# Inverse roots and sigmoids of a vision tower through Ln and Exp of one table set

## The chip, the cores and the metric

One core of a Trainium2 chip. The time is the device time of one execution in microseconds (us), the median of the runs; lower is better. The kernel is one launch: it loads the inputs from HBM, computes the whole tower and writes the output. Its engines are TensorE (PE; PEld is its weight load), VectorE (DVE), ScalarE (ACT), GpSimd (POOL) and SyncE (SP); each runs its own list of instructions in order and waits for others on semaphores.

## The reference

The input is 16 images of 64 channels and 64 x 64 pixels. A pooling attention makes 64 tokens of 64 channels per image; four blocks follow, each added to its input after a LayerNorm (without gain, eps 1e-5).

```python
h = tok(x)                                   # 8x8 windows, 8 heads: softmax attention of the mean query
h = h + attn(layernorm(h))                   # layernorm(x)*g+b, single-head attention with position bias,
                                             # projection, layernorm(out)*g+b
h = h + memory(layernorm(h))                 # product keys: two top-16, best 16 of 256 sums, softmax; gathers 16 rows
                                             # of key and value tables for each of 8 heads, causal attention
h = h + diff(layernorm(h))                   # softmax1 - lam*softmax2 per head pair;
                                             # out = (out-mu)*rsqrt(var+eps)*gamma+beta, times (1-lambda_init),
                                             # times sigmoid(x @ Wg + bg), projection
h = h + ffn(layernorm(h))                    # router; y = gelu(x @ w1 + b1) @ w2 + b2 for the best 31 of 64 tokens
```

gelu is the tanh form, which equals z * sigmoid(2 * 0.79788 * (z + 0.044715 z^3)).

## The kernel before

Two images are one pair: 128 tokens on the 128 partitions, so there are eight pairs. A pair passes through four parts, which the kernel writes as Python generators, one for each engine. `front` has the pooling, the first attention and the queries of the product keys; `search` the two top-16 searches, which end in 128 row numbers per token (`idx_stage`) and their weights; GpSimd's `gather` then fetches the rows, one indirect DMA of 128 rows for each of the 128 columns of row numbers, from the two tables laid side by side in HBM; `rows` sums them with their weights on TensorE in eight chunks of 16; `back` has the attention over the sums, the differential attention and the feed-forward, and stores the result.

The parts of neighbouring pairs run interleaved: `in_turns` takes from each generator up to its next `yield`, in rotation, so that the order on each engine is written out by hand. In the loop an iteration i holds front(i+2), search(i+1), back(i-1) and rows(i), and `ROWS_AT` says at which turns a chunk of rows is taken. The first pair's front and search run alone, with the search in two halves of four heads, so that gathers can begin after the first half; at the end back(6) runs beside rows(7), and back(7) alone. GpSimd has a loop of its own: for each pair it waits for the row numbers (`s_idx`), copies them to `idx_live`, and issues the 128 gathers; before each chunk of 16 it waits until TensorE has summed the chunk of the pair before in the same place (`s_gu`).

The steps that the change touches:

- `deviation(k)` in ScalarE's `front` (lines 810 to 812), four times per pair, and lines 901 and 939 in `back`: ScalarE makes sqrt(var + eps) of a 128x1 tile by one Sqrt whose bias operand is the tile `eps`. VectorE's `normalize` (lines 976 to 984) has made mean and variance before it, waits for it, takes the reciprocal in line 983 and normalizes in line 984.
- line 933, the same for the eight heads of the differential attention (128x8); VectorE takes its reciprocal in line 1260 and multiplies with it in line 1261.
- line 916, Exp of minus the gates (128x256, `g3`); VectorE adds 1 and takes the reciprocal in lines 1257 and 1258, between line 1255 (the product with gamma) and line 1260.
- line 947, Exp for the gelu's sigmoid (128x256, `z1b`); VectorE adds 1 and takes the reciprocal in lines 1289 and 1290 and multiplies in line 1291. Lines 1285 to 1287 (the router's column) stand ahead of them.
- `preload(func)` (lines 780 to 782): an activation of the 128x1 tile `eps` into a scratch tile, put where ScalarE is to load a table before it is needed. It is called once at the start and, in the parts that run alone (`alone=True`), eight times: four in front(0) and four in back(7).

Sqrt and Exp belong to different table sets, and a load (ACT_TABLE_LOAD) is put automatically ahead of each activation whose set is not the loaded one.

VectorE's steps follow each other by a semaphore: `step(ins)` counts the instruction up on a semaphore and waits for it, and the number of such steps in a part is a constant at the end of the file (`FRONT_STEPS`, `BACK_STEPS`).

Of the kernel before, what the change touches and what calls it, by code (L numbers as in the profile page):

```python
# [21 lines left out]
ALU = mybir.AluOpType  # L22
ACT = mybir.ActivationFunctionType
AX = mybir.AxisListType

P = 128
# [9 lines left out]
D3 = 32  # L36
HID = 256
KEEP = N // 2 - 1
EPS = 1e-5
NEG = -1e30  # L40
# [10 lines left out]
GELU_C = 2.0 * 0.7978845608028654  # L51
# [57 lines left out]
def vit_tower_kernel(nc, a, out):  # L109
    pairs = a["xw"].shape[0] // P  # L110
    with ExitStack() as ctx:
        def sb(name, shape, dt=F32):
            return ctx.enter_context(nc.sbuf_tensor(name, shape, dt))

        def sem(name):
            return ctx.enter_context(nc.semaphore(name))
# [13 lines left out]
        pos20, pos50, head_off, eps = part("pos20"), part("pos50"), part("head_off"), part("eps")  # L130
# [44 lines left out]
        mv_f = sb("mv_f", [P, 2])  # L175
        std_f = sb("std_f", [P, 1])
# [62 lines left out]
        mv_b = sb("mv_b", [P, 2])  # L239
        std_b = sb("std_b", [P, 8])  # L240
# [4 lines left out]
        g3 = sb("g3", [P, 256])  # L245
# [3 lines left out]
        table_seed = sb("table_seed", [P, 1])  # L249
# [9 lines left out]
        mean3 = sb("mean3", [P, 8])  # L259
        o3T = v3  # L260
        z1 = q3T
        z1b = g3
# [42 lines left out]
        s_varf = sem("front_variances")  # L305
        s_stdf = sem("front_deviations")
# [57 lines left out]
        s_varb = sem("back_variances")  # L364
        s_stdb = sem("back_deviations")
# [7 lines left out]
        s_g3x = sem("diff_gates_exps")  # L373
# [13 lines left out]
        s_gx = sem("gelu_exps")  # L387
# [388 lines left out]
        def _(eng):  # L776
# [3 lines left out]
            def preload(func):  # L780

                eng.activation(table_seed[:, :], eps[:, :], func)

            def front(p, alone=False):
# [16 lines left out]
                if alone:  # L801
                    preload(ACT.Sqrt)
# [7 lines left out]
                def deviation(k):  # L810
                    eng.wait_ge(s_varf, 4 * p + k)
                    eng.activation(std_f[:, :], mv_f[:, 1:2], ACT.Sqrt, bias=eps[:, :]).then_inc(s_stdf, 1)
# [4 lines left out]
                if alone:  # L817
                    preload(ACT.Exp)
# [13 lines left out]
                if alone:  # L832
                    preload(ACT.Sqrt)
# [4 lines left out]
                if alone:  # L838
                    preload(ACT.Exp)
# [35 lines left out]
            def back(p, alone=False):  # L875
# [21 lines left out]
                if alone:  # L897
                    preload(ACT.Sqrt)
                yield
                eng.wait_ge(s_varb, 3 * p + 1)  # L900
                eng.activation(std_b[:, 0:1], mv_b[:, 1:2], ACT.Sqrt, bias=eps[:, :]).then_inc(s_stdb, 1)
# [3 lines left out]
                if alone:  # L905
                    preload(ACT.Exp)
# [8 lines left out]
                eng.wait_ge(s_g3e, p + 1)  # L915
                eng.activation(g3[:, :], g3[:, :], ACT.Exp, scale=-1.0).then_inc(s_g3x, 1)
# [12 lines left out]
                if alone:  # L929
                    preload(ACT.Sqrt)  # L930
                yield
                eng.wait_ge(s_varb, 3 * p + 2)
                eng.activation(std_b[:, :], mean3[:, :], ACT.Sqrt, bias=eps[:, :], scale=1.0 / D3).then_inc(s_stdb, 1)
# [5 lines left out]
                eng.activation(std_b[:, 0:1], mv_b[:, 1:2], ACT.Sqrt, bias=eps[:, :]).then_inc(s_stdb, 1)  # L939
# [3 lines left out]
                if alone:  # L943
                    preload(ACT.Exp)
# [13 lines left out]
            preload(ACT.Exp)  # L958
            in_turns(front(0, alone=True))
# [11 lines left out]
            in_turns(back(pairs - 1, alone=True))  # L971
# [3 lines left out]
        def _(eng):  # L975
            def normalize(step, p, k, n, o, i, stats, mv, std, s_var, s_std):

                step(eng.bn_stats(stats[:, :], i), apart=True)
                eng.bn_aggr(mv[:, :], stats[:, :]).then_inc(s_var, 1)
                yield  # L980
                eng.wait_ge(s_var, n * p + k)
                eng.wait_ge(s_std, n * p + k)
                step(eng.reciprocal(std[:, 0:1], std[:, 0:1]))
                return eng.tensor_scalar(o, i, mv[:, 0:1], std[:, 0:1], ALU.subtract, ALU.mult)
# [211 lines left out]
            def back(p):  # L1196
# [92 lines left out]
                step(eng.tensor_scalar(z1b[:, :], z1b[:, :], 1.0, None, ALU.add))  # L1289
                step(eng.reciprocal(z1b[:, :], z1b[:, :]))  # L1290
# [73 lines left out]
FRONT_STEPS = 29  # L1364
SEARCH_STEPS = 33
FIRST_STEPS = 24
BACK_STEPS = 39
# [98 lines left out]
```

## Time and profile before

| what | value |
|---|---|
| runs | 1491.22, 1495.5, 1496.24 us; median 1495.5 |
| profiled execution, its span | 1495.97 us, 1494.2 us |
| busy: PE, DVE, ACT, POOL | 49%, 49%, 24%, 67% of the span |
| reciprocals of 128x256, lines 1258 and 1290 | 8 of 1754 ns, 8 of 1753 ns |
| gathers | 1024, 999.1 us busy |

Times in the rows are microseconds from the start of the span unless they are marked ns or stand in a column of means. A row of the timeline has start, length, engine, line, operation, output<-inputs with shapes, and in brackets how long the engine was idle before it and what it waited for; an arrow names the releaser. The `x` behind a shape is a count of instructions. "issue" is idle time in which the engine waited for nothing that the profile shows. The matmul clock that the throttle granted was 0.572 of full speed as a mean over the span.

### The profile page before, as it was taken

How to read it: one execution, taken by the hardware profiler on the slowest of the kernel's cores; microseconds unless marked ns; L12 is line 12 of the kernel's file. 1: busy time of each engine (PE TensorE's matmuls, PEld its weight loads, DVE VectorE, ACT ScalarE, POOL GpSimd, SP SyncE). 2: the span in 40 equal slices, each digit the busy share in tenths (PEclk: the TensorE clock that was granted, in tenths of full speed). 3: DMA queues.
4: the chain of work that ended last, by engine and by line, in shares of the span. 5: the costliest groups of instructions: out<-in, count | busy, mean ns of one | idle time of the engine just before them, and what ended most of it. 6: DMA issues, size and time to landing. Idle time of an engine off the chain costs nothing. (4 is left out here: it accounts for less than half of the span.)

```text
span 1494.2 us, 16407 instructions
## 1 busy us (share of the span) xinstructions
PE 726.9 (49%) x4952; PEld 527.2 (35%) x4952; DVE 728.5 (49%) x2969; ACT 353.0 (24%) x998; POOL 1001.9 (67%) x1037
## 2 busy tenths in 40 slices
PE   4512731866657753576256651675236212622253
PEld 3401520646345542364235431544123102421132
DVE  3276266268569664565357554656236500222015
ACT  2200210223433330234013420343024100400032
POOL 0017777777777777777777777777777777777710
PEclk9555555556665655556556555666555555555555
DMA  5201411231411411141113211111111111111100
GB/s 208 113 6 51 166 52 49 87 129 51 163 51 51 162 51 55 51 161 52 54 50 118 96 52 52 51 49 53 53 52 51 51 54 51 53 53 53 53 9 1
DMA packets 37884, 105.33 MB, mean 70 GB/s; under 512 B 17968, under 2 KB 17968, under 8 KB 34480
## 3 DMA queue, kind: packets, MB, share of 16 engines
q0 software_dynamic: 32768, 67.17, 15.6%
q1 hardware_dynamic: 3456, 33.56, 5.6%
q10 hardware_dynamic: 1584, 3.82, 0.7%
q14 instruction: 57, 0.47, 0.1%
q8 instruction: 19, 0.31, 0.1%
HBM read 104.22 MB, written 0.26 MB: 70 GB/s over the span
## 5 line engine op out<-in xcount | busy, mean ns | idle before, releaser
L462 POOL DMA_INDIRECT gath<-in_table,idx_live x1024 | 999.1, 976 | 317.2 <-issue 307.2
L608 PE MATMUL sums<-gath,w_live 128*32 128x128 f32 x2048 | 129.6, 402 | 404.5 <-DMA gath<-in_table,idx_live 404.5
L608 PEld LDWEIGHTS sums<-gath,w_live 128*32 128x32 f32 x2048 | 73.4, 153 | 451.7 <-DMA gath<-in_table,idx_live 416.2
L1207 DVE TENSOR_REDUCE max<-back 128x4 f32<-128x512 f32 x16 | 10.9, 690 | 209.4 <-PE back L651 209.0
L520 PE MATMUL front<-probT_a,xT 128*128 128x32 f32 x512 | 94.8, 363 | 0.0
L520 PEld LDWEIGHTS front<-probT_a,xT 128*128 128x128 f32 x512 | 94.3, 290 | 0.9 <-issue 0.9
L454 POOL COPY idx_live<-idx_stage 128x64 uint32<-128x64 uint32 x2 | 0.5, 240 | 104.8 <-DVE idx_stage L1134 104.8
L778 ACT ACTIVATE k_exp<-back 64x512 f32<-64x512 f32 x16 | 8.6, 584 | 238.6 <-PE back L639 238.6
L920 ACT ACTIVATE sp<-back,max 128x128 f32<-128x128 f32 x128 | 44.9, 391 | 24.9 <-DVE max L1230 24.8
L660 PE MATMUL back<-packed,sp 128*128 128x128 f32 x64 | 16.3, 430 | 59.6 <-DVE sp L1213 59.6
L995 DVE TENSOR_REDUCE qsum<-xw 128x32 f32<-128x2048 f32 x16 | 35.9, 2280 | 16.9 <-issue 13.8
L591 PE MATMUL front<-packed,fidx 64*64 64x64 f32 x64 | 5.8, 323 | 76.7 <-DVE fexp L1124 76.7
L1029 DVE TENSOR_TENSOR q_exp<-front,packed 128x512 f32<-128x512 f32 x16 | 11.1, 692 | 64.8 <-PE front L527 64.8
L705 PE MATMUL back<-k_exp,q3T 128*128 128x512 f32 x64 | 41.1, 729 | 0.0
L1118 DVE TENSOR_REDUCE fidx<-sims 128x16 f32<-128x800 f32 (+1 forms) x42 | 39.1, 930 | 1.4
L1115 DVE TENSOR_TENSOR sims<-pos,packed 128x800 f32<-128x800 f32 (+1 forms) x42 | 39.0, 929 | 0.9
L1004 DVE TENSOR_SCALAR qp<-front,packed 128x64 f32<-128x64 f32 x8 | 2.3, 284 | 73.7 <-PE front L486 73.7
L1230 DVE TENSOR_REDUCE max<-back 128x4 f32<-128x512 f32 x32 | 22.1, 692 | 32.4 <-PE back L705 32.4
L778 ACT ACTIVATE prob_a<-sums 128x512 f32<-128x512 f32 x16 | 9.5, 591 | 109.7 <-PE sums L608 109.7
L651 PE MATMUL back<-kv,k_exp 64*128 64x128 f32 x128 | 35.0, 428 | 0.0
L778 ACT ACTIVATE sp<-back 128x512 f32<-128x512 f32 x32 | 18.2, 596 | 70.0 <-PE back L660 38.4
L660 PEld LDWEIGHTS back<-packed,sp 128*128 128x128 f32 x64 | 11.7, 218 | 62.9 <-DVE sp L1213 62.3
(277 smaller groups left out, 1816.5 us busy)
## 6 DMA issues: line engine op xcount, KB each, us to landing
xw<-in_xw SPq DMA_DIRECT2D x16, 1024.0 KB, 6.6
xT<-in_xT SPq DMA_DIRECT2D x8, 2048.0 KB, 14.3
gath<-in_table,idx_live POOLq DMA_INDIRECT x1024
packed<-in_packed ACTq DMA_DIRECT2D x1, 1665.5 KB, 19.9
packed<-in_packed ACTq DMA_DIRECT2D x1, 1320.5 KB, 11.5
packed<-in_packed ACTq DMA_DIRECT2D x1, 490.0 KB, 6.3
out_h<-out_sb ACTq DMA_DIRECT2D x8, 32.0 KB
```

The lines of the kernel that those rows point to most:

```text
L462: eng.indirect_dma_start(gath[:, t, :], None, a["table"], bass.IndirectOffsetOnAxis(idx_live[:, side, t:t + 1], axis=0))\
L520: ins = eng.matmul(FB[2 + u // 512][:, u % 512:u % 512 + 32], xT[:, gw, q * P:(q + 1) * P], probT_a[:, u:u + 32], start=True, stop=True)
L608: ins = eng.matmul(sums[g:g + 32, c % 4 * P:(c % 4 + 1) * P], w_live[:, lo:lo + 32], gath[:, t, :], start=(t % 4 == 0), stop=(t % 4 == 3))
L651: ins = eng.matmul(BB[1 + n][:, h % 4 * P:(h % 4 + 1) * P], qc[:, h * P:(h + 1) * P], kv[0:C, :, h], start=False, stop=(h % 4 == 3))
L660: ins = eng.transpose(BB[1 + h // 4][:, h % 4 * P:(h % 4 + 1) * P], s2[:, h * P:(h + 1) * P], ident[:, :])
L705: eng.matmul(BB[n % 3][:, :], q3T[:, m * P:(m + 1) * P], k_exp[:, m, half * 4:half * 4 + 4, :], start=False, stop=True).then_inc(s_s3, 1)
L778: eng.activation(o, i, ACT.Copy, scale=scale).then_inc(s, 1)
L920: ins = eng.activation(s3[:, h, :], BB[h // 4 % 3][:, h % 4 * P:(h % 4 + 1) * P], ACT.Exp, bias=max3[:, h:h + 1], accum_out=sum3[:, h:h + 1])
L995: ins = eng.tensor_reduce(qsum[:, n * 32:(n + 1) * 32], xw[:, n * 2048:(n + 1) * 2048].rearrange("p (w x) -> p w x", w=32), AX.X, ALU.add)
L1115: step(eng.tensor_tensor(o, bc(pos[:, h:h + n, j:j + 8], [nc_], [3]), bc(places_of[:, :], [n, 8], [1, 2]), ALU.is_equal))
L1118: step(eng.tensor_reduce(fidx[:, :].rearrange("p (h j) -> p h j", h=NH)[:, h:h + n, j:j + 8], o, AX.X, ALU.add))
L1230: eng.tensor_reduce(max3[:, 4 * n:4 * n + 4], BB[n % 3][:, :].rearrange("p (h x) -> p h x", h=4), AX.X, ALU.max, negate=True).then_inc(s_m ...
```

## The change

Every Sqrt followed by a reciprocal becomes exp(-0.5 * ln(var + eps)) on ScalarE, and every 1 / (1 + exp(-z)) becomes exp(-ln(1 + exp(-z))) on ScalarE. Between the passes, which work in place, ScalarE waits for its own semaphore. VectorE's additions and reciprocals for them go, and its step counts with them. All automatic table loads and the preloads are replaced with one load, written by hand, of the set that holds Ln, Exp and Copy. Four semaphores are new.

```diff
@@ constants
+LN_EXP_COPY = 6
@@ ScalarE, front
-            def preload(func):
-
-                eng.activation(table_seed[:, :], eps[:, :], func)
-
-            def front(p, alone=False):
+            def front(p):
...
-                if alone:
-                    preload(ACT.Sqrt)
...
                 def deviation(k):
                     eng.wait_ge(s_varf, 4 * p + k)
-                    eng.activation(std_f[:, :], mv_f[:, 1:2], ACT.Sqrt, bias=eps[:, :]).then_inc(s_stdf, 1)
+                    eng.activation(std_f[:, :], mv_f[:, 1:2], ACT.Ln, bias=eps[:, :]).then_inc(s_lnf, 1)
+                    eng.wait_ge(s_lnf, 4 * p + k)
+                    eng.activation(std_f[:, :], std_f[:, :], ACT.Exp, scale=-0.5).then_inc(s_stdf, 1)
@@ ScalarE, back
                 eng.wait_ge(s_varb, 3 * p + 1)
-                eng.activation(std_b[:, 0:1], mv_b[:, 1:2], ACT.Sqrt, bias=eps[:, :]).then_inc(s_stdb, 1)
+                eng.activation(std_b[:, 0:1], mv_b[:, 1:2], ACT.Ln, bias=eps[:, :]).then_inc(s_lnb, 1)
+                eng.wait_ge(s_lnb, 3 * p + 1)
+                eng.activation(std_b[:, 0:1], std_b[:, 0:1], ACT.Exp, scale=-0.5).then_inc(s_stdb, 1)
...
                 eng.wait_ge(s_g3e, p + 1)
+                eng.activation(g3[:, :], g3[:, :], ACT.Exp, scale=-1.0).then_inc(s_g3l, 1)
+                eng.wait_ge(s_g3l, 2 * p + 1)
+                eng.activation(g3[:, :], g3[:, :], ACT.Ln, bias=1.0).then_inc(s_g3l, 1)
+                eng.wait_ge(s_g3l, 2 * p + 2)
                 eng.activation(g3[:, :], g3[:, :], ACT.Exp, scale=-1.0).then_inc(s_g3x, 1)
...
                 eng.wait_ge(s_varb, 3 * p + 2)
-                eng.activation(std_b[:, :], mean3[:, :], ACT.Sqrt, bias=eps[:, :], scale=1.0 / D3).then_inc(s_stdb, 1)
+                eng.activation(std_b[:, :], mean3[:, :], ACT.Ln, bias=eps[:, :], scale=1.0 / D3).then_inc(s_lnb, 1)
+                eng.wait_ge(s_lnb, 3 * p + 2)
+                eng.activation(std_b[:, :], std_b[:, :], ACT.Exp, scale=-0.5).then_inc(s_stdb, 1)
...
                 eng.wait_ge(s_ge, p + 1)
-                eng.activation(z1b[:, :], z1b[:, :], ACT.Exp, scale=-GELU_C).then_inc(s_gx, 1)
+                eng.activation(z1b[:, :], z1b[:, :], ACT.Exp, scale=-GELU_C).then_inc(s_gxl, 1)
+                eng.wait_ge(s_gxl, 2 * p + 1)
+                eng.activation(z1b[:, :], z1b[:, :], ACT.Ln, bias=1.0).then_inc(s_gxl, 1)
+                eng.wait_ge(s_gxl, 2 * p + 2)
+                eng.activation(z1b[:, :], z1b[:, :], ACT.Exp, scale=-1.0).then_inc(s_gx, 1)
...
             eng.wait_ge(s_cf, 16)
-            preload(ACT.Exp)
-            in_turns(front(0, alone=True))
+
+            eng.add_instruction(mybir.InstLoadActFuncSet(name=nc.get_next_instruction_name(),
+                                                         act_func_set_id=LN_EXP_COPY, ins=[], outs=[]))
+            in_turns(front(0))
@@ VectorE, normalize
                 eng.wait_ge(s_std, n * p + k)
-                step(eng.reciprocal(std[:, 0:1], std[:, 0:1]))
                 return eng.tensor_scalar(o, i, mv[:, 0:1], std[:, 0:1], ALU.subtract, ALU.mult)
@@ VectorE, back
                 eng.wait_ge(s_g3x, p + 1)
-                step(eng.tensor_scalar(g3[:, :], g3[:, :], 1.0, None, ALU.add))
-                step(eng.reciprocal(g3[:, :], g3[:, :]))
                 eng.wait_ge(s_stdb, 3 * p + 2)
-                step(eng.reciprocal(std_b[:, :], std_b[:, :]))
...
                 eng.wait_ge(s_gx, p + 1)
-                step(eng.tensor_scalar(z1b[:, :], z1b[:, :], 1.0, None, ALU.add))
-                step(eng.reciprocal(z1b[:, :], z1b[:, :]))
                 eng.tensor_tensor(z1[:, :], z1[:, :], z1b[:, :], ALU.mult).then_inc(s_gl, 1)
@@ step counts
-FRONT_STEPS = 29
+FRONT_STEPS = 25
...
-BACK_STEPS = 39
+BACK_STEPS = 32
```

## Rows read from the trace of the kernel before

**Rows 1.** Waits of GpSimd: who waited for whom, total us, times, longest us.
```profile
POOL gath L462 <- issue: 307.2, 1008, 0.3
POOL idx_live L454 <- DVE idx_stage L1134: 104.8, 1, 104.8
```

**Rows 2.** Busy us by stretch (from:to, length; engines with counts; clock, DMA, GB/s).
```profile
0.00:106.47 106.47, 44.00 (x207) 32.94 (x207) 47.35 (x204) 18.71 (x46) 0.44 (x5) 0.66 0.28 113
...
272.81:439.19 166.38, 108.96 (x690) 82.35 (x690) 103.50 (x413) 56.49 (x157) 126.81 (x129) 0.61 0.30 102
...
1099.91:1264.08 164.17, 55.30 (x420) 37.84 (x420) 61.12 (x232) 27.45 (x84) 124.64 (x130) 0.52 0.18 52
...
1425.86:1494.20 68.34, 33.70 (x144) 23.27 (x144) 26.30 (x67) 24.45 (x82) 0.00 (x0) 0.57 0.00 1
```

**Rows 3.** Lines 1134 and 447: duration ns min/median/max, first and last start.
```profile
L1134 DVE CAST idx_stage<-front x9: 225/291/292, 104.9 to 1191.9; 128x128 uint32<-128x128 f32 x7, 128x64 uint32<-128x64 f32 x2
L447 POOL COPY idx_live<-idx_stage x7: 294/305/345, 271.7 to 1263.0; 128x128 uint32<-128x128 uint32 x7
```

**Rows 4.** Line 462: durations as in rows 3, then its group (busy us, mean ns).
```profile
L462 POOL DMA_INDIRECT gath<-in_table,idx_live x1024: 940/944/1872, 106.5 to 1423.3; - x171
...
L462 POOL DMA_INDIRECT gath<-in_table,idx_live x1024 | 999.1, 976 | 317.2 <-issue 307.2
```

**Rows 5.** Timeline of GpSimd: two gathers.
```profile
386.11 1.65 POOL L462 DMA_INDIRECT gath<-in_table,idx_live  x1 [0.30 <-issue]
...
417.71 0.97 POOL L462 DMA_INDIRECT gath<-in_table,idx_live  x1 [0.30 <-issue]
```

**Rows 6.** Timeline of VectorE beside these two gathers.
```profile
385.96 0.99 DVE L1117 TENSOR_TENSOR sims<-sims,sims_b 128x800 f32<-128x800 f32 x1
...
417.89 0.29 DVE L1257 TENSOR_SCALAR g<-g 128x256 f32<-128x256 f32 x1
```

**Rows 7.** Timeline of ScalarE in the prologue.
```profile
20.06 0.60 ACT L778 ACTIVATE qk<-front 128x512 f32<-128x512 f32 x1 [12.76 <-PE front L490]
...
56.07 0.29 ACT L812 ACTIVATE std_f<-mv_f,packed 128x1 f32<-128x1 f32 x1 [7.49 <-DVE mv_f L979]
...
71.08 1.28 ACT L782 ACT_TABLE_LOAD   x1
72.37 0.20 ACT L782 ACTIVATE table_seed<-packed 128x1 f32<-128x1 f32 x1
72.48 0.25 ACT L778 ACTIVATE xcT<-front 64x128 f32<-64x128 f32 x1
```

**Rows 8.** Timeline of VectorE in the prologue, the first norm.
```profile
56.47 0.16 DVE L983 RECIPROCAL std_f<-std_f 128x1 f32<-128x1 f32 x1 [0.43 <-ACT std_f L812]
56.67 0.32 DVE L984 TENSOR_SCALAR xn_f<-h_f,mv_f,std_f 128x64 f32<-128x64 f32 x1
```

**Rows 9.** Timeline of TensorE in the prologue, the transpose of line 563.
```profile
71.82 0.39 PE L563 MATMUL front<-packed,xn_f 128*64 128x128 f32 x1 [4.17 <-DVE xn_f L984]
```

**Rows 10.** Timeline of ScalarE in the last pair's back half.
```profile
1453.10 0.48 ACT L916 ACTIVATE g<-g 128x256 f32<-128x256 f32 x1
1456.48 0.37 ACT L920 ACTIVATE sp<-back,max 128x128 f32<-128x128 f32 x1 [2.90 <-DVE max L1230]
...
1473.12 0.30 ACT L933 ACTIVATE std_b<-mean,packed 128x8 f32<-128x8 f32 x1 [4.20 <-DVE mean L1252]
...
1486.29 0.42 ACT L947 ACTIVATE g<-g 128x256 f32<-128x256 f32 x1 [2.44 <-DVE g L1282]
```

**Rows 11.** Timeline of VectorE there: the products behind the two reciprocals.
```profile
1475.80 0.42 DVE L1261 TENSOR_TENSOR o<-o,std_b 128x256 f32<-128x256 f32 x1
...
1489.31 0.43 DVE L1291 TENSOR_TENSOR q3T<-q3T,g 128x256 f32<-128x256 f32 x1
```

**Rows 12.** Groups of ScalarE by line, the table loads: count, busy us, mean ns.
```profile
L812 ACT ACT_TABLE_LOAD x14 | 18.0, 1283 | 0.2
...
L856 ACT ACT_TABLE_LOAD x1 | 1.3, 1283 | 0.0
```

More of the change, by code:

```diff
@@ L248, in vit_tower_kernel @@
         sums_sb = prob_a[:, 0:512]
-        table_seed = sb("table_seed", [P, 1])
         s3 = sp2[:, :].rearrange("p (h x) -> p h x", x=P)
@@ L305, in vit_tower_kernel @@
         s_varf = sem("front_variances")
+        s_lnf = sem("front_logarithms")
         s_stdf = sem("front_deviations")
@@ L364, in vit_tower_kernel @@
         s_varb = sem("back_variances")
+        s_lnb = sem("back_logarithms")
         s_stdb = sem("back_deviations")
@@ L372, in vit_tower_kernel @@
         s_g3e = sem("diff_gates_in")
-        s_g3x = sem("diff_gates_exps")
+        s_g3l = sem("diff_gates_logarithms")
+        s_g3x = sem("diff_gates_ready")
         s_s3 = sem("diff_scores")
@@ L386, in vit_tower_kernel @@
         s_ge = sem("gelu_arguments")
-        s_gx = sem("gelu_exps")
+        s_gxl = sem("gelu_logarithms")
+        s_gx = sem("gelu_factors")
         s_gl = sem("gelu_done")
@@ L816, in front @@
                 deviation(2)
-                if alone:
-                    preload(ACT.Exp)
                 yield
@@ L831, in front @@
                 copy(o1T[:, :], FB[3][0:C, 0:P], s_o1c)
-                if alone:
-                    preload(ACT.Sqrt)
                 yield
@@ L837, in front @@
                 deviation(4)
-                if alone:
-                    preload(ACT.Exp)
                 yield
@@ L873, in rows, with back @@
                 copy_turned(p, 0)
-            def back(p, alone=False):
+            def back(p):
                 eng.wait_ge(s_qb, p + 1)
@@ L896, in back @@
                 copy(o2T[:, :], BB[0][:, :], s_o2c)
-                if alone:
-                    preload(ACT.Sqrt)
                 yield
                 eng.wait_ge(s_varb, 3 * p + 1)
-                eng.activation(std_b[:, 0:1], mv_b[:, 1:2], ACT.Sqrt, bias=eps[:, :]).then_inc(s_stdb, 1)
+                eng.activation(std_b[:, 0:1], mv_b[:, 1:2], ACT.Ln, bias=eps[:, :]).then_inc(s_lnb, 1)
+                eng.wait_ge(s_lnb, 3 * p + 1)
+                eng.activation(std_b[:, 0:1], std_b[:, 0:1], ACT.Exp, scale=-0.5).then_inc(s_stdb, 1)
                 yield
@@ L904, in back @@
                 copy(xbT[:, :], BB[2][0:C, 0:P], s_xbtc)
-                if alone:
-                    preload(ACT.Exp)
                 yield
@@ L928, in back @@
                     copy(a3T[:, n * 512:(n + 1) * 512], BB[1 + n][:, :], s_a3tc)
-                if alone:
-                    preload(ACT.Sqrt)
                 yield
                 eng.wait_ge(s_varb, 3 * p + 2)
-                eng.activation(std_b[:, :], mean3[:, :], ACT.Sqrt, bias=eps[:, :], scale=1.0 / D3).then_inc(s_stdb, 1)
+                eng.activation(std_b[:, :], mean3[:, :], ACT.Ln, bias=eps[:, :], scale=1.0 / D3).then_inc(s_lnb, 1)
+                eng.wait_ge(s_lnb, 3 * p + 2)
+                eng.activation(std_b[:, :], std_b[:, :], ACT.Exp, scale=-0.5).then_inc(s_stdb, 1)
                 yield
@@ L938, in back @@
                 eng.wait_ge(s_varb, 3 * p + 3)
-                eng.activation(std_b[:, 0:1], mv_b[:, 1:2], ACT.Sqrt, bias=eps[:, :]).then_inc(s_stdb, 1)
+                eng.activation(std_b[:, 0:1], mv_b[:, 1:2], ACT.Ln, bias=eps[:, :]).then_inc(s_lnb, 1)
+                eng.wait_ge(s_lnb, 3 * p + 3)
+                eng.activation(std_b[:, 0:1], std_b[:, 0:1], ACT.Exp, scale=-0.5).then_inc(s_stdb, 1)
                 yield
@@ L942, in back @@
                 copy(xbT[:, :], BB[0][0:C, 0:P], s_xbtc)
-                if alone:
-                    preload(ACT.Exp)
                 yield
                 eng.wait_ge(s_ge, p + 1)
-                eng.activation(z1b[:, :], z1b[:, :], ACT.Exp, scale=-GELU_C).then_inc(s_gx, 1)
+                eng.activation(z1b[:, :], z1b[:, :], ACT.Exp, scale=-GELU_C).then_inc(s_gxl, 1)
[3 more added lines that the diff above has]
+                eng.activation(z1b[:, :], z1b[:, :], ACT.Exp, scale=-1.0).then_inc(s_gx, 1)
                 yield
@@ L957, in _ @@
             eng.wait_ge(s_cf, 16)
-            preload(ACT.Exp)
-            in_turns(front(0, alone=True))
+            eng.add_instruction(mybir.InstLoadActFuncSet(name=nc.get_next_instruction_name(),
+                                                         act_func_set_id=LN_EXP_COPY, ins=[], outs=[]))
+            in_turns(front(0))
             in_turns(search(0, 0))
@@ L970, in _ @@
             in_turns(back(pairs - 2), rows(pairs - 1))
-            in_turns(back(pairs - 1, alone=True))
+            in_turns(back(pairs - 1))
             eng.wait_ge(s_st, 16 * (pairs + 1))
```

## The prediction

> **What bounds the kernel now.** I read the waits of GpSimd first. The reader is to see that each of the 1008 gathers that follows another was held up by 0.3 us of issue alone, and that the only long wait is the 104.8 us ahead of the first gather [rows 1]. So once the row indices of the first four heads are there, GpSimd issues 1024 gathers end to end, and the kernel has three stretches. Busy time by stretch gives their sizes [rows 2]: 106.47 us of prologue (front and half a search of the first pair), then the gathers, then 68.34 us from the landing of the last rows to the end, in which the last pair's back half runs alone. The seven full pairs between take from 164.17 to 166.38 us each; from 106.47 to 1264.08 that is 1157.61 us together. Whatever ScalarE and VectorE save between the first gather and the last landing shortens nothing by itself. That they are not close to holding GpSimd up is in the index tile: its last write is at 1191.9, GpSimd takes it at 1263.0, 71 us later [rows 3].
>
> What the other engines can do to that stretch is stretch a gather. The median gather is 944 ns, the mean 976, the longest 1872 [rows 4]; (976 - 944) x 1024 = 32.8 us of the run are stretch. The gather at 386.11 shows how: it began while VectorE's product of two SBUF tiles (line 1117, 385.96 to 386.95) was running, and ended at 387.76, 0.81 us behind the end of that product, instead of at 387.05 [rows 5, 6]. Which gathers are caught depends on where these products fall in a grid of 944 ns plus 0.3 us.
>
> **The change part by part.** All of it touches ScalarE and VectorE; no DMA, no matmul and no wait of GpSimd moves.
>
> *Six LayerNorm deviations per pair* (four in front, two in back). Today: Sqrt with the eps operand starts 56.07 and takes 0.29, the reciprocal starts at 56.47 (0.16 long), the normalization at 56.67: 0.60 from Sqrt to normalization [rows 7, 8]. After: Ln with the same operands, 0.29; a wait of ScalarE on its own semaphore, w; Exp of 128x1 without a bias tile, for which the nearest row is the seed activation, 0.20 [rows 7]; and 0.11 from ScalarE's end to VectorE's start (56.36 to 56.47). That is 0.60 + w. ScalarE has no such own wait in the trace; VectorE's own wait behind the reciprocal is 0.04 (56.63 to 56.67), the wait across engines 0.11. I take 0.04, since it is the same kind of wait. So each norm gets 0.04 slower, at worst 0.20 (Exp at 0.29, w at 0.11), at best 0 (no gap). On the path stand four in the prologue (+0.16) and two in the last back (+0.08). Behind the waiting Ln stands, where a part runs alone, only the copy of the turned tile, which needs the norm anyway.
>
> *The preloads.* Eight table loads with their seed activations go from the two stretches where a part runs alone, and the first load moves behind the wait for the constants; its cover is the 12.76 us for which ScalarE then waits for TensorE, up to 20.06 [rows 7]. All but one lie in the shadow of TensorE or VectorE: ScalarE still waits 7.49 us ahead of the first Sqrt [rows 7] and 4.20 and 2.44 ahead of lines 933 and 947 [rows 10]. The one: load at 71.08, seed at 72.37, copy of the turned input at 72.48 [rows 7], while the transpose that it copies ended at 71.82 + 0.39 = 72.21 [rows 9]. With a gap of 0.04 the copy would start at 72.25, 0.23 earlier; with 0.11, 0.16 earlier. I take 0.23. Prologue: 0.16 - 0.23 = -0.07, from -0.23 to +0.64.
>
> The Trainium skill (ScalarE: Activation LUTs, section What ACT_TABLE_LOAD costs) puts a drain of about 1380 ns behind each load, 2.66 us in all. By that the copy would have waited until 71.08 + 2.66 = 73.74 and this step would be worth about 1.5, the whole sum -4.8; it ran at 72.48, and from load to seed there are 1.29 us, so the row decides.
>
> *The deviation of the differential attention* (128x8, last back). Today the Sqrt starts at 1473.12 [rows 10]; VectorE adds 1 to the gates, inverts them (128x256, 1754 ns by the table of the page above) and then the deviations, and comes to the product of line 1261 at 1475.80 [rows 11]: 2.68. The two gate steps leave VectorE, so it is bound by ScalarE: 0.30 + 0.04 + 0.21 + 0.11 = 0.66. Gain 2.02; with both slower prices (0.30 and 0.11) 0.82, gain 1.86; without a gap 0.62, gain 2.06. (0.21 is the seed's 0.20 for eight columns.) What is late next is this pair of passes itself; VectorE's product with gamma runs beside it.
>
> *The gates* get two more passes on ScalarE. They start at 1453.10; 0.48 + 0.04 + 0.51 + 0.04 + 0.42 ends near 1454.6, and ScalarE's next work, the scores' Exp of line 920, waits for VectorE until 1456.48 [rows 10]. Cost nothing; without that cover 1.0. (0.51 is Ln's: 0.42 as line 947's Exp of the same shape, and 0.29 - 0.20 = 0.09 for the bias tile, by the difference of Sqrt and seed in [rows 7].)
>
> *The GELU factor.* Today Exp starts at 1486.29 [rows 10] and the product of line 1291 at 1489.31 [rows 11], 3.02 later, with the addition and the other 1754 ns reciprocal between. After: 0.42 + 0.04 + 0.51 + 0.04 + 0.42 + 0.11 = 1.54. Gain 1.48; with Ln at 0.42 and no gaps 1.37, gain 1.65; with three passes of 0.48, the 0.09 and waits of 0.11, 1.86 in all, gain 1.16. Everything behind line 1291 moves with it.
>
> *The loops.* 75 table loads of 1.283 us go, L812 with 14 and L856 with 1 the first and last of eleven groups [rows 12], 96 us of ScalarE in all, and per pair eleven activations come and eleven steps of VectorE go. All of it lies beside the gathers: 0 from the cover, unless the products fall elsewhere in the grid. Bounds of that from [rows 2]: seven pairs like the shortest, 7 x 164.17 - 1157.61 = -8.4; like the longest, 7 x 166.38 - 1157.61 = +7.0. I take 0, as nothing in the rows says which way.
>
> The two removed additions (lines 1257, 1289) could hold gathers too: if each of the 14 in seven pairs cost one its 0.29, 4.1 us more would go, to 1488.1. But at 417.89 line 1257 runs beside a gather that began at 417.71 and took 0.97 [rows 5, 6]: at most 0.03 is lost there, 0.4 in 14. That such a one-input operation between SBUF tiles shuts GpSimd out for its whole length if it starts first is a rule of the Trainium skill (SBUF — State Buffer, section Who interferes with whom); here the gather began first, and the trace shows no place where the rule's other case would cost anything.
>
> **Sum.** -0.07 - 2.02 - 1.48 + 0.08 = -3.5, at the bounds -3.9 and -2.0. The profiled execution took 1495.97, of which 1494.20 is its span and 1.77 lies around it; that gives 1492.5. The median of the three runs is 0.5 lower, 1495.5, so I write 1492.2, between 1492.5 and the 1492.0 that the median gives. The three runs lie 5 us apart, more than the sum.
>
> **The rivals.** One: the stretch of the gathers shrinks. For it: the last of the seven pairs already takes 164.17 [rows 2]. Against: products such as line 1117's [rows 6] are untouched. All seven pairs at 164.17 give 1492.2 - 8.4 = 1483.8; from a shrinkage of 1.2 on it is faster by more than 0.3% (4.5 us, about what a measurement of this kernel can tell from no change).
>
> Two, the other side: the stretch grows. VectorE's work after the removed steps moves up by some 2 us in each pair, and a product that today begins just behind a gather's start begins just ahead of the next. All pairs at 166.38 give 1492.2 + 7.0 = 1499.2, and from 3.3 us of growth on the kernel is slower than its median. Against: it takes the worst pair seven times.
>
> Three: the two passes cost what the reciprocals did, by longer waits or a slower Ln, and the ends gain nothing: 1495.5. Against: even the slow bounds leave 2.0.
>
> Four: ScalarE's loads did pace the loop and their 96 us show in part. Against it: GpSimd's waits of 0.3. All of it would give 1396.
>
> **How the numbers follow.** Forecast, with the stretch between 1.2 less and 3.3 more: 0.53, range 1491.0 to 1495.5. Rival one beyond 1.2: 0.34, and 0.01 for the lock by removed additions. Rival two: 0.08, of which 0.05 still lies within 0.3%. Three: 0.03. Four: 0.01. Faster: 0.34 + 0.01 + 0.01 = 0.36. Within 0.3%: 0.53 + 0.05 + 0.03 = 0.61. Slower: 0.03. The range of 1486 to 1497 leaves out the far ends of rivals one and two and all of four, some 0.15.
>
> **What would show it.** After: one table load; first gather near 106.4; last landing to end near 64.9 instead of 68.34; line 1261's product 0.66 behind the start of its Ln, and line 1291's 1.54 behind its Exp; seven pairs at about 1158 and a mean gather near 976. A shorter norm than 0.60, or an own wait of ScalarE above 0.11, makes a term wrong; a mean gather off by more than 3 ns (3.3 us over 1024) makes the time wrong whatever the ends do; a wait of GpSimd above 1 us between gathers breaks the reading of the bound.

## The result and the profile after

Nine runs of the kernel after gave a median of 1488.07 us (1486.95 to 1493.09), nine of the kernel before 1492.93 (1491.22 to 1496.24). The ratio is 0.9969, its 95% interval 0.9956 to 0.9982: 4.6 us less, between 2.7 and 6.6. It is faster; whether by more than the 0.3% named in the prediction, the interval doesn't tell (4.5 us lie inside it). The profiled execution took 1493.09, the slowest of its nine, and its span of 1491.3 is 2.9 shorter than the one before.

The page's busy times and ScalarE's one load group of after:

```profile
PE 724.5 (49%) x4952; PEld 522.7 (35%) x4952; DVE 687.6 (46%) x2881; ACT 281.7 (19%) x1003; POOL 1002.7 (67%) x1037
```

```profile
L959 ACT ACT_TABLE_LOAD x1 | 1.3, 1283 | 7.2 <-DMA packed<-in_packed 7.2
```

ScalarE's and VectorE's work shrank, the many loads of [rows 12] became one, and GpSimd's work stayed. Its waits and its gathers in the run after (columns as in [rows 1, 4]):

```profile
POOL gath L466 <- issue: 307.3, 1008, 0.3
POOL idx_live L458 <- DVE idx_stage L1135: 103.7, 1, 103.7
```

```profile
L466 POOL DMA_INDIRECT gath<-in_table,idx_live x1024 | 999.9, 976 | 317.3 <-issue 307.3
```

This is the picture of [rows 1, 4]: gathers end to end, 976 ns each. The gain must lie in the ends. Busy time by stretch of after, cut at the same events as [rows 2]:

```profile
0.00:105.31 105.31, 43.00 (x207) 32.32 (x207) 46.77 (x200) 13.51 (x41) 0.44 (x5) 0.69 0.28 114
1263.51:1425.66 162.15, 51.98 (x404) 34.58 (x404) 23.49 (x64) 22.96 (x85) 121.82 (x128) 0.54 0.19 52
1425.66:1491.30 65.64, 34.56 (x144) 24.04 (x144) 21.66 (x60) 20.72 (x81) 0.00 (x0) 0.55 0.00 1
```

The end stretch went from 68.34 [rows 2] to 65.64, the prologue from 106.47 to 105.31. From the first gather to the last pair's start it took 1263.51 - 105.31 = 1158.20, where 1157.61 stood before; the last pair took 0.4 more.

Inside the end stretch of after, the deviation of the differential attention (timeline of ScalarE and VectorE):

```profile
1473.83 0.30 ACT L927 ACTIVATE std_b<-mean,packed 128x8 f32<-128x8 f32 x1 [5.71 <-DVE mean L1253]
1474.16 0.21 ACT L929 ACTIVATE std_b<-std_b 128x8 f32<-128x8 f32 x1
1474.50 0.42 DVE L1259 TENSOR_TENSOR o<-o,std_b 128x256 f32<-128x256 f32 x1 [0.38 <-ACT std_b L929]
```

and the GELU factor:

```profile
1485.02 0.42 ACT L943 ACTIVATE g<-g 128x256 f32<-128x256 f32 x1 [3.95 <-DVE g L1280]
1485.47 0.42 ACT L945 ACTIVATE g<-g 128x256 f32<-128x256 f32 x1
1485.92 0.42 ACT L947 ACTIVATE g<-g 128x256 f32<-128x256 f32 x1
...
1486.43 0.42 DVE L1287 TENSOR_TENSOR q3T<-q3T,g 128x256 f32<-128x256 f32 x1 [0.54 <-ACT g L947]
```

From the first pass to VectorE's product are 0.67 and 1.41 us, where [rows 10, 11] had 2.68 and 3.02. VectorE now waits for the second and third pass by name. That is 2.01 + 1.61 = 3.62 off the path. Only 2.70 of it shows in this one execution, because TensorE gave some back. The memory's output projection and TensorE's stretch around it (from:to, length, busy us with count, granted clock, DMA share, GB/s), before and then after:

```profile
1443.12 1.10 PE L677 MATMUL back<-packed,o2T 128*128 128x64 f32 x8 [0.70 <-ACT o2T L778]
...
1443.00:1444.20 1.20, 1.08 (x8) 1.00 0.00 0
```

```profile
1442.93 1.97 PE L681 MATMUL back<-packed,o2T 128*128 128x64 f32 x8 [0.70 <-ACT o2T L782]
...
1442.90:1444.90 2.00, 1.97 (x8) 0.50 0.00 0
```

The same eight matmuls took 0.87 longer, at a granted clock of 0.50 (1.2 GHz) where the run before had 1.00 (2.4 GHz). Without that the end would be 3.57 shorter. The change doesn't set the level: the repeat below had 1.97 there, the run with four more products cut 1.10.

### The profile page after: what moved, and what is told of

Its sections match the earlier page's. It is cut to its first block, busy times and chain, and to the rows that moved or that the text cites. A ratio compares the mean times of both kernels' runs of the same rounds, so it can differ in the third digit from the quotient of the medians.

```text
span 1491.3 us, 16266 instructions
## 1 busy us (share of the span) xinstructions
PE 724.5 (49%) x4952; PEld 522.7 (35%) x4952; DVE 687.6 (46%) x2881; ACT 281.7 (19%) x1003; POOL 1002.7 (67%) x1037
## 4 chain that ended last, share of the span: by engine, by line
POOL 66%; issue 22%; PE 5%; DVE 3%; DMA 2%; ACT 2%; POOLq 0%; DVEq 0%; SPq 0%
POOL gath L466 66%; PE front L524 1%; DMA gath<-in_table,idx_live 1%; DMA xw<-in_xw 1%; ACT sp L916 0%; PE back L655 0%; PE front L494 0%; PE front L507 0%; PE front L580 0%; PE back L720 0%; PE front L531 0%; PE front L497 0%; DVE gath L1118 0%; DVE fidx L1119 0%; ACT sp L880 0%
## 5 line engine op out<-in xcount | busy, mean ns | idle before, releaser
L709 PE MATMUL back<-k_exp,q3T 128*128 128x512 f32 x64 | 44.2, 780 | 0.0
L595 PEld LDWEIGHTS front<-packed,fidx 64*64 64x64 f32 x64 | 4.3, 211 | 80.0 <-issue 80.0
```

The source lines that it names most:

```text
L709: eng.matmul(BB[n % 3][:, :], q3T[:, m * P:(m + 1) * P], k_exp[:, m, half * 4:half * 4 + 4, :], start=False, stop=True).then_inc(s_s3, 1)
```

## Experiments

Theory: the gain is the two sigmoids of the last pair, and nothing that ScalarE or VectorE saves beside the gathers counts, unless it changes how long a gather takes. Rivals: the loads or the loop have a share; the passes cost more or less than charged.

**The kernel after, again**, with the next three on one chip.

> The changed kernel once more, as the yardstick of the three beside it. Theory (the two ends pay: two reciprocals of 128x256 and one of 128x8 that left VectorE's path in the last back half, the loop pays nothing): 0.997 of the kernel before, some 1488 to 1489 us. Rival (the loop pays too, through fewer stretched gathers): the same time, but a mean gather below 976 ns where the time is at its median.

1489.23 (nine runs), before 1493.57 (20 runs), ratio 0.9969 [0.9956, 0.9983]: the same. Its mean gather was 974 ns, below the 976 that the rival named. The rival falls all the same: in the run below with the sigmoids back on VectorE beside the gathers the mean is 974 too.

**Automatic loads.** Only the load by hand is left out, so that a load goes ahead of each change between Ln and Exp again:

```diff
-            eng.add_instruction(mybir.InstLoadActFuncSet(name=nc.get_next_instruction_name(),
-                                                         act_func_set_id=LN_EXP_COPY, ins=[], outs=[]))
```

> The changed kernel without the load written by hand, so that loads are placed automatically: one ahead of each Ln and one ahead of the Exp behind it, 22 for each pair, some 177 in all, 226 us of ScalarE. Theory: in the loop they lie beside the gathers and cost nothing; first gather to last landing stays within 2 us. At the ends: prologue 4 x 1.29 (the load between Ln and Exp) + 0.28 (the load ahead of the second norm's Ln, 1.00 us of idle there) = 5.4 later; last back half 3 x 1.29 for the three deviations, 2.58 for the gelu, about 0.6 for the gates (their passes would end at 1457.9 where the scores' Exp starts at 1457.3) = 7.0. Sum +12.5, about 1500.5 us, 1.005 of before. Rival (loads pace the loop as well): seven pairs with 28 us more of ScalarE each, up to 198 us more. Rival by the drain of the Trainium skill (ScalarE: Activation LUTs, section What ACT_TABLE_LOAD costs), 2.66 us for each switch: about +26 at the ends, 1514 us.

1501.64 (six runs), ratio 1.0051 [1.0034, 1.0067]: 12.4 above the repeat. The profile has 145 loads, 18 in each pair and one more, where 177 were expected. In its last back half (timeline of ScalarE):

```profile
1477.11 0.30 ACT L927 ACTIVATE std_b<-mean,packed 128x8 f32<-128x8 f32 x1 [4.41 <-DVE mean L1250]
1477.42 1.28 ACT L929 ACT_TABLE_LOAD   x1
1478.72 0.21 ACT L929 ACTIVATE std_b<-std_b 128x8 f32<-128x8 f32 x1
```

A load between two passes costs 1.30 from its start to the next operation. The first gather started at 108.2, where the repeat had 102.9, and from the last gather's start to the end were 75.7 instead of 68.1: 5.3 and 7.6 at the two ends. Between first and last gather lay 1315.8, in the repeat 1315.6. The 126 loads beside the gathers (seven pairs of 18) cost nothing. The Trainium skill (ScalarE: Activation LUTs, section What ACT_TABLE_LOAD costs) puts about 1283 ns for the load and about 1380 ns of drain behind it; the first agrees with 1.28, the second shows in none of these rows.

**Sigmoids back on VectorE**, norms and load as in after (the gates' edit; `z1b` has the same):

```diff
-                eng.activation(g3[:, :], g3[:, :], ACT.Exp, scale=-1.0).then_inc(s_g3l, 1)
-                eng.wait_ge(s_g3l, 2 * p + 1)
-                eng.activation(g3[:, :], g3[:, :], ACT.Ln, bias=1.0).then_inc(s_g3l, 1)
-                eng.wait_ge(s_g3l, 2 * p + 2)
                 eng.activation(g3[:, :], g3[:, :], ACT.Exp, scale=-1.0).then_inc(s_g3x, 1)
...
+                step(eng.tensor_scalar(g3[:, :], g3[:, :], 1.0, None, ALU.add))
+                step(eng.reciprocal(g3[:, :], g3[:, :]))
```

> The changed kernel with both sigmoids' addition and reciprocal back on VectorE in all pairs (one load by hand, norms by Ln and Exp as in the changed kernel). Theory: line 1259's product starts 1.77 later in the last back half (0.33 + 1.79 behind the product with gamma instead of 0.38) and the gelu's product 1.61 later; +3.4, some 1491.5 us, 0.999 of before; loop unchanged. Rival (the gain is the 75 table loads that went): stays at 1488, 0.997.

1492.92 (12 runs), ratio 0.9989 [0.9976, 1.0002]: 3.7 of the 4.3 between the medians of before and the repeat are gone. Its ScalarE and VectorE show what came back on the path (timeline, last back half):

```profile
1471.36 0.30 ACT L923 ACTIVATE std_b<-mean,packed 128x8 f32<-128x8 f32 x1 [5.72 <-DVE mean L1245]
1471.69 0.21 ACT L925 ACTIVATE std_b<-std_b 128x8 f32<-128x8 f32 x1
...
1471.69 0.29 DVE L1250 TENSOR_SCALAR g<-g 128x256 f32<-128x256 f32 x1
1472.01 1.75 DVE L1251 RECIPROCAL g<-g 128x256 f32<-128x256 f32 x1
1473.80 0.43 DVE L1253 TENSOR_TENSOR o<-o,std_b 128x256 f32<-128x256 f32 x1
```

The deviation's second pass ended at 1471.90, but the product waited for the reciprocal until 1473.80. From the first pass to the product are 2.44 us, 1.77 more than after; for the GELU factor it is 3.02 (1484.33 to 1487.35), 1.61 more. Both are as expected.

**Sigmoids on VectorE except in the last pair**:

```diff
-            def back(p):
+            def back(p, last=False):
...
+                if last:
+                    eng.wait_ge(s_g3x, p + 1)
+                    eng.wait_ge(s_stdb, 3 * p + 2)
+                else:
+                    eng.wait_ge(s_g3x, p + 1)
+                    step(eng.tensor_scalar(g3[:, :], g3[:, :], 1.0, None, ALU.add))
+                    step(eng.reciprocal(g3[:, :], g3[:, :]))
+                    eng.wait_ge(s_stdb, 3 * p + 2)
```

> The sigmoids' addition and reciprocal on VectorE in the first seven pairs, by Ln and Exp on ScalarE in the last pair alone. Theory (only the last pair's count): the time of the changed kernel, 0.997, 1488 to 1489 us. Rival (VectorE's relief in the loop shortens the gathers' stretch by the 1.1 us that the measured gain has over my 3.5): 1489 to 1490, and a mean gather 1 ns longer.

1487.9 (six runs), ratio 0.996 [0.9944, 0.9975]: as after. Seven of eight pairs of the sigmoid edit are worth nothing that shows; the mean gather is 974 ns. It is the medians that tell this, not one execution: from the last gather's start to the end this run's profile has 70.0 and the repeat's 68.1, with the same code there. Two products of the scores took 1.91, then 1.62 us here where the repeat had 1.11 and 1.02; TensorE's granted clock over that stretch was 0.50 here and 0.76 in the repeat.

**What does stretch a gather.** The prediction left the loop at 0 because it couldn't say where VectorE's products would fall in the grid of gathers. The traces give the rule. From the repeat, VectorE and then GpSimd:

```profile
236.67 0.99 DVE L1116 TENSOR_TENSOR sims<-pos,packed 128x800 f32<-128x800 f32 x1
```

```profile
235.71 0.94 POOL L466 DMA_INDIRECT gath<-in_table,idx_live  x1 [0.30 <-issue]
236.96 1.52 POOL L466 DMA_INDIRECT gath<-in_table,idx_live  x1 [0.30 <-issue]
```

The second gather began 0.29 into a VectorE operation on two SBUF tiles and ended at 238.48, 0.82 behind that operation's end, as in [rows 5, 6]. And from the run with the sigmoids on VectorE except in the last pair, VectorE and GpSimd:

```profile
413.18 1.75 DVE L1269 RECIPROCAL g<-g 128x256 f32<-128x256 f32 x1
```

```profile
413.33 0.94 POOL L466 DMA_INDIRECT gath<-in_table,idx_live  x1 [0.30 <-issue]
414.58 0.94 POOL L466 DMA_INDIRECT gath<-in_table,idx_live  x1 [0.30 <-issue]
```

Two gathers began under a reciprocal and took their normal 0.94. In the run before, 14 gathers began under one of the reciprocals of 128x256 and one under a removed addition, and none took more than 0.95; so what the change took from VectorE had not stretched a gather there. (An addition can: in the run with the sigmoids back, three gathers that began 0.12 or 0.13 into one took 0.98 and ended 0.81 or 0.82 behind it. That is 0.04 each.) It is not the operation's name: in the run before, 12 gathers began under products that also have two inputs, but one of them in PSUM (`front` or `back`), early enough to be held by the 0.82; they took 0.94 or 0.95. Of 80 that began early enough under products of two SBUF tiles, 72 ended within 0.03 of the 0.82. Seven of the other eight began in the first 0.02 us of the product and took 0.94 to 0.96; in the repeat one that began 0.05 into its product still took 0.94. The Trainium skill (SBUF — State Buffer, section Who interferes with whom) says that a VectorE instruction with two SBUF inputs contends with a GpSimd instruction that reads SBUF, and one with a single input doesn't outside its two-port modes; the rows of the product and of the reciprocal agree. Two runs test it on the lookups of the search. The first leaves them out:

```diff
+                    if part is None:
+                        at8 = 0 if j == 0 else 8
+                        step(eng.tensor_copy(fidx[:, :].rearrange("p (h j) -> p h j", h=NH)[:, h:h + n, j:j + 8],
+                                             rows_of[:, h:h + n, at8:at8 + 8]))
+                        yield
+                        continue
```

> The kernel after, without the comparison and the product of VectorE that look up the picked rows in the search of the pairs behind the first (two operations in each of six lookups; a copy of eight candidate rows stands in their place, so GpSimd fetches valid rows that are not the picked ones). Worked out from the traces before and after: a gather that starts while a VectorE operation on two SBUF tiles runs ends 0.82 us behind the end of that operation, and these two lines held the gathers up by 15.8 and 1.4 us in the run after. Theory one (two SBUF inputs on VectorE stretch a gather): 17 us go, 1489.2 - 17 = 1472, mean gather 976 - 17 = 959 ns, ratio to the kernel before about 0.986. Rival (the stretch belongs to the gathers' own transfers, and VectorE only happens to be running): 1489, mean gather 974 to 976, ratio 0.997.

1472.07 (four runs), ratio 0.9864 [0.9842, 0.9886].

```profile
L466 POOL DMA_INDIRECT gath<-in_table,idx_live x1024 | 979.1, 956 | 317.1 <-issue 306.8 <-POOL idx_live L451 5.3 <-DMA gath<-in_table,idx_live 1.8
```

That is the gathers' group of this run. The mean fell from the repeat's 974 to 956 ns, 18 us over 1024. This kernel fetches other rows than the picked ones, so that alone doesn't settle it. The second run cuts each of the two operations in four and leaves nothing out (the product is cut like the comparison shown):

```diff
-                    step(eng.tensor_tensor(o, bc(pos[:, h:h + n, j:j + 8], [nc_], [3]),
-                                           bc(places_of[:, :], [n, 8], [1, 2]), ALU.is_equal))
...
+                    for h0, h1, j0, j1 in cuts:
+                        ins = eng.tensor_tensor(o[:, h0:h1, j0:j1, :],
+                                                bc(pos[:, h + h0:h + h1, j + j0:j + j1], [nc_], [3]),
+                                                bc(places_of[:, :], [h1 - h0, j1 - j0], [1, 2]), ALU.is_equal)
+                    step(ins)
```

> The kernel after, with these comparisons and products each cut into four operations of a quarter of the elements, back to back, in the pairs behind the first; nothing is left out. If a waiting gather is let in at the end of the operation that runs (theory one), it waits for a quarter of 0.8 to 1.0 us at the most: 14 to 17 us go, 1472 to 1475, mean gather 960 to 963 ns, ratio 0.986 to 0.988, although VectorE gets 36 instructions more in each pair. If operations that follow each other without a wait hold it out like one long one (rival), nothing goes and the longer row adds up to 5: 1489 to 1494, mean 976 or more. The rival of the run without lookups gives 1489 here too.

1475.22 (five runs), ratio 0.9886 [0.9868, 0.9904], mean gather 957 ns. VectorE and GpSimd of this run:

```profile
236.85 1.20 DVE L1121 TENSOR_TENSOR sims<-pos,packed 128x200 f32<-128x200 f32 x4
```

```profile
237.35 0.97 POOL L466 DMA_INDIRECT gath<-in_table,idx_live  x1 [0.30 <-issue]
```

The gather began half a microsecond into the row of four and ended after 0.97; held to 0.82 behind the whole row, it would have taken 1.52. It is let in at the end of the piece that runs, though VectorE pauses nowhere. So the stretch belongs to these operations. VectorE has 36 instructions more in a pair, and the kernel is 1.1% faster than before.

**Four more products alike**: the spread of the queries and of the weights in four pieces, the products with a reciprocal as four operations with a scalar per partition.

```diff
-                    pv = prob_a[:, n * 512:(n + 1) * 512].rearrange("p (u x) -> p u x", u=4)
-                    eng.tensor_tensor(pv, pv, bc(sum_a[:, 4 * n:4 * n + 4], [P], [2]), ALU.mult).then_inc(s_pa, 1)
+                    for g in range(4 * n, 4 * n + 4):
+                        pv = prob_a[:, g * P:(g + 1) * P]
+                        ins = eng.tensor_scalar(pv, pv, sum_a[:, g:g + 1], None, ALU.mult)
+                    ins.then_inc(s_pa, 1)
```

> As the one with the cut lookups, and four more products of two SBUF tiles changed alike: the spread of the pool's queries and the spread of the weights in four pieces, the two products with a reciprocal as four operations with a scalar per partition. In the run after these four held the gathers up by 5.1, 1.6, 1.6 and 1.0 us. Theory one: 6 to 9 us less than with the cut lookups alone, 1464 to 1468, mean gather 953 to 957 ns; the prologue pays up to 1 of that back, as these lines stand on its path too. Rival (held out like one long one): 1489 to 1495.

1471.65 (five runs), ratio 0.9864 [0.9846, 0.9881], mean gather 954 ns; like the version before it, it is faster than both kernels. The expected 1464 to 1468 was too much: from 957 to 954 ns are 3 us, not 6 to 9, and the interval overlaps that of the cut lookups, so a gain over those is not shown. Part of the miss is in the traces: with the lookups already cut, the four products held the gathers that began under them up by 7.3 us, not by the 9.2 of the run after, and in pieces they still cost 1.9.

**TensorE's start.** First gathers began at 106.5 (before), 105.3 (after) and 102.9 (repeat). TensorE in the prologue of after, then of the repeat:

```profile
21.66 3.41 PE L497 MATMUL front<-packed,q_exp 128*128 128x1 f32 x16
25.45 1.94 PE L507 MATMUL front<-xw,qk 128*32 128x128 f32 x32
```

```profile
21.51 2.15 PE L497 MATMUL front<-packed,q_exp 128*128 128x1 f32 x16
23.82 1.08 PE L507 MATMUL front<-xw,qk 128*32 128x128 f32 x32
```

The same code, and matmuls 1.8 times as long, though the record of the granted clock has 1.00 from 21 to 28 us in both. The theory was that TensorE's idle start decides, so the next run gives it work ahead:

```diff
             eng.wait_ge(s_cf, 16)
+            for _ in range(4):
+                eng.matmul(BB[0][:, :], ident[:, :], packed[:, 0:512], start=True, stop=True)
```

> The kernel after, with four products of 128x512 on constants added on TensorE between the landing of the first constants (7.2 us) and its first work (15.6 us), into a bank that later work overwrites. In two profiled runs of the kernel after, the sixteen one-column products of the key bias took 3.41 and 2.15 us, the thirty-two window products behind them 1.94 and 1.08 each time, and the first gather started at 105.3 and 102.9 us. Theory (TensorE's idle start decides which it gets): 1.08 in every run, first gather at 101.5 to 103.5, times as the faster ones of the kernel after: median 1487, ratio to the kernel before 0.995 to 0.996, and the runs nearer to each other. Rival (its idle start is not the cause): the same mix, 1489, 0.997. If the four products last past 15.6 us, their excess is added.

1487.74 (eight runs), ratio 0.9962 [0.9947, 0.9977]; the profiled run had 1.08 for the 32 products and its first gather at 102.35. That spoke for the theory, so the four added products went together with all the cut operations:

> The version with the cut lookups and the four other products changed alike, and the four products added at TensorE's start. Theory: both gains stand side by side: mean gather 954 to 957 ns, first gather 102 to 104, the one-column products of the key bias 2 us instead of 3.4; against the version without the added products (1471.65, of which the profiled run had the first gather at 106) 1 to 3 us less: median 1468 to 1471, ratio 0.983 to 0.986. Rival (the added products change nothing, as later waits absorb them): 1471 to 1473.5, ratio 0.9864.

1472.6 (four runs), ratio 0.9857 [0.9834, 0.9881]; against the version without the added products no gain. Its TensorE:

```profile
7.04 6.44 PE L757 MATMUL back<-packed 128*128 128x512 f32 x8 [7.04 <-DMA packed<-in_packed]
...
21.40 3.41 PE L497 MATMUL front<-packed,q_exp 128*128 128x1 f32 x16
...
25.19 1.94 PE L507 MATMUL front<-xw,qk 128*32 128x128 f32 x32
```

The slow rows came with the added work too, first gather at 106.45. An idle start is not what decides. But in these two runs the record shows TensorE's level beside the rows (TensorE by stretch, columns as above): first the run with the added products alone, then this one.

```profile
21.50:25.00 3.50, 3.50 (x65) 1.00 0.00 0
```

```profile
25.00:28.00 3.00, 3.00 (x42) 0.50 0.00 0
```

Behind the added products both had fallen to 0.50 (from 18 to 21 us); one was back at 1.00 by 21.5, with the row of 1.08, the other stood at 0.50 until 29.5, with the row of 1.94. So 1.08 is what these products take at 2.4 GHz and 1.94 what they take at 1.2. In the runs without added products the record has 1.00 from the start of the span, before TensorE has done anything, until behind 28 us (repeat) and 33 us (after). That their slow rows are the lower level too is argued from the equal lengths; their record doesn't show it. Why TensorE is back at the upper level earlier in one execution than in another stays open. What is shown is the price of these rows: with the prologue of after unchanged, first gathers came at 101.7 to 102.9 in three runs with the 1.08 row and at 105.3 to 106.1 in three with the 1.94 row. Those 2.4 to 4.4 us are as large as the change.

**The bias tile.** A wrong price of the prediction. The eps tile becomes the bias of three Exps: the GELU factor's last, shown here, and alike those of the norms in `front` and of the 128x8 deviation.

```diff
-                eng.activation(z1b[:, :], z1b[:, :], ACT.Exp, scale=-1.0).then_inc(s_gx, 1)
+                eng.activation(z1b[:, :], z1b[:, :], ACT.Exp, bias=eps[:, :], scale=-1.0).then_inc(s_gx, 1)
```

> The kernel after, with the eps tile given as bias to the Exp of each norm (128x1 and 128x8) and to the last Exp of the GELU factor (128x256); it adds 1e-5 to exponents, nothing else. The prediction charged 0.09 for a bias tile, as Ln with eps takes 0.29 and Exp without a bias 0.20 at 128x1; but the GELU's Ln took 0.42, as Exp of the same shape. Theory one (a bias tile costs 0.09 where the operation is short and hides in a long one): Exp 0.29 at 128x1, 0.30 at 128x8, 0.42 at 128x256. Rival one (a bias tile costs it everywhere): 0.29, 0.30, 0.51. Rival two (it was the function, not the bias): 0.20, 0.21, 0.42. The time: 0.09 in six norms of the two ends, up to 0.6 more than the kernel after, which one look can't tell.

One run, 1490.08, too few to tell anything from the time. ScalarE's groups of this run (count, busy us, mean ns):

```profile
L812 ACT ACTIVATE std_f<-std_f,packed 128x1 f32<-128x1 f32 x32 | 9.4, 294 | 1.0
...
L947 ACT ACTIVATE g<-g,packed 128x256 f32<-128x256 f32 x8 | 4.1, 507 | 0.3
...
L945 ACT ACTIVATE g<-g 128x256 f32<-128x256 f32 x8 | 3.3, 416 | 0.3
```

Rival one of the expectation holds: the tile costs 0.09 at every size, 507 against 416 ns at 128x256, 301 against 208 at 128x8 and 294 against 203 at 128x1. The Ln of line 945 names no tile, since its bias is the constant 1.0, and costs what Exp costs. (`L937`, a norm of `back`, kept its Exp without the tile, as did line 895.)

## Why the prediction was right, and where it missed

- *The bound.* Held. GpSimd's only long wait is the first [rows 1]; 126 loads more beside the gathers, or the sigmoids of seven pairs on the other engine, moved nothing.
- *The deviation of 128x8.* Forecast 0.66 from Ln to the product, measured 0.67; ScalarE's wait on its own semaphore is 0.03 (1474.13 to 1474.16), 0.04 was taken.
- *The GELU factor.* Forecast 1.54, measured 1.41. This term was mis-sized: Ln was charged with 0.51, of which 0.09 for a bias tile, by the difference of [rows 7]. The difference was read rightly as the tile's price, but this Ln has no tile; it took 0.42. The two waits took 0.03 each, not 0.04, and VectorE followed after 0.09, not 0.11. The gain was 1.61, where the forecast said 1.48. The Trainium skill (ScalarE: Activation LUTs, section What ACT_TABLE_LOAD costs) gives the rule: each operand of one value per partition adds about 93 ns, constants nothing; 507 - 416 = 91 agrees.
- *The gates.* Held. Their third pass ended at 1455.33, and the scores' Exp started at 1457.33, after a wait of 2.00 for VectorE's maxima.
- *The norms and the preload.* Held. The first norm in the prologue of after:

```profile
55.35 0.29 ACT L810 ACTIVATE std_f<-mv_f,packed 128x1 f32<-128x1 f32 x1 [6.86 <-DVE mv_f L981]
55.67 0.20 ACT L812 ACTIVATE std_f<-std_f 128x1 f32<-128x1 f32 x1
55.98 0.31 DVE L985 TENSOR_SCALAR xn_f<-h_f,mv_f,std_f 128x64 f32<-128x64 f32 x1 [0.67 <-ACT std_f L812]
```

  0.63 from Ln to the normalization, 0.64 forecast, 0.60 before [rows 7, 8]. After, the transpose [rows 9] started at 71.26 and the turned tile's copy at 71.69, 0.04 behind the transpose's end, as forecast. The first Ln stood 0.72 ahead of the Sqrt of before, the transpose 0.56 and the copy 0.79: the four norms cost 0.16 and the preload gave back 0.23, as forecast, -0.07 together. The prologue as a whole missed: 105.31 instead of 106.4. The change doesn't account for the 0.72, since Ln started at 55.35 where Sqrt had started at 56.07 [rows 7], before any changed step on the path; TensorE had a granted clock of 0.95 from 51 to 54.6 us where the run before had 0.50.
- *The loop.* Forecast 0, measured +0.59 in seven pairs and the mean gather at 976 as before: from the first gather's start to the last's it is 1316.8 before [rows 4], 1317.8 after and 1314.9 to 1315.8 in the next four profiled runs. That is 1 or 2 of either sign, not the 8.4 and 7.0 of rivals one and two. That removed additions hardly held a gather was right, though the row read for it shows something else: the gather at 417.71 [rows 5] began under the product of line 1255 (417.44 to 417.85) and ended 0.83 behind that, so its 0.03 are not line 1257's. The gathers that began under a reciprocal took 0.94 too.
- *Rival three* (passes as dear as reciprocals) fell with the 0.67 and 1.41, *rival four* (loads paced the loop) with the automatic loads.
- *The time.* The forecast of 1492.2 stands 4.1 above the median. 2.6 of it is the starting point: three runs of before had their median at 1495.5, nine at 1492.93. The sum of -3.5 lies inside -2.7 to -6.6; with the GELU term mended it is -3.6. The range of 1486 to 1497 held the time, but it is 11 wide for a change of 3.5, so that says little. The narrower 1491.0 to 1495.5 that the prediction gave the forecast itself did not hold it, and it would not have with the starting point mended (1488.07 + 2.57 = 1490.6). The border of 0.3% is too near the result to say which of the two cases came true. What speaks for the mechanism is the two products' rows and the runs with the sigmoids moved back, not the time.

## To carry to other kernels

Count a removed instruction only where the chain runs through it: of 71 us that ScalarE and 41 us that VectorE were less busy, 4.6 came off the time, from the one stretch where nothing ran beside them. Give constants to an activation as constants, not as a tile of one value per partition, and load one set by hand if it holds all functions: between two passes a load costs 1.3. Where GpSimd issues gathers end to end, look for VectorE operations on two SBUF tiles and cut the long ones; that was worth some three times this change (ratios 0.9886 and 0.9864 against 0.9969).

## What was not expected of the hardware

- A gather that begins under a VectorE operation with two SBUF inputs, other than in its first 0.05 us, ends no earlier than 0.82 us behind it; cutting that operation into four without any pause lets the gather in between the pieces (974 to 957 ns in the mean). A 1.75 us reciprocal under the same gathers costs them nothing.
- Matmuls of the same shapes took 1.08 us in one execution and 1.94 in another, at a granted clock of 1.00 and 0.50, and four large matmuls ahead of them did not settle which. Up to a run's first change of level the record of the clock has 1.00 beside either length.
